# Attention of one layer of a graph network: operands of the product of probabilities and values exchanged

**Profiler page.** One profiled execution on the slowest core, in us unless ns is written; L12 is line 12 of the kernel. 1 busy time (PEld: TensorE's weight loads), 2 busy tenths in 40 slices (PEclk: granted clock), 3 DMA queues, 4 the chain that ended last, 5 costly groups with the idle time before them and its releaser, 6 DMA issues.

```text
span 4383.9 us, 132374 instructions
## 1 busy us (share of the span) xinstructions
PE 4290.7 (98%) x48414; PEld 3770.2 (86%) x48414; DVE 3017.6 (69%) x5638; ACT 3118.7 (71%) x5770; POOL 1179.9 (27%) x1227
## 2 busy tenths in 40 slices
PE   8999999999999999999999999999999999999999
PEld 7888888888888888888888888888888888888887
DVE  5648966489564895648956489564886648866498
ACT  5837968379683896738967389673896739867398
POOL 5324310244102431024310243102431024301243
PEclk9999999999999999999999999999999999999999
DMA  6423122131221312203123031230312303113031
GB/s 206 171 81 89 43 72 75 69 89 47 73 90 50 95 40 73 110 31 94 41 72 123 22 91 52 60 134 18 86 59 57 134 15 83 63 53 134 21 80 61
DMA packets 107234, 334.99 MB, mean 76 GB/s; under 512 B 20336, under 2 KB 38896, under 8 KB 103152
## 3 DMA queue, kind: packets, MB, share of 16 engines
q1 hardware_dynamic: 93600, 284.82, 20.3%
q0 software_dynamic: 13008, 41.71, 3.5%
HBM read 233.26 MB, written 30.28 MB: 60 GB/s over the span
## 4 chain that ended last, share of the span: by engine, by line
PE 52%; issue 36%; POOL 7%; DVE 2%; SPq 1%; DMA 1%; ACT 1%; POOLq 0%; DVEq 0%; ACTq 0%
PE ps L1323 16%; PE ps L1369 11%; PE ps L1231 8%; PE ps L1172 4%; PE ps L1174 4%; PE ps L1173 4%; PE ps L1251 2%; POOL stat L582 2%; PE ps L1282 2%; SPq L454 1%; POOL O L866 1%; POOL X L851 1%; POOL X L862 1%; POOL stat L580 1%; DMA arena<-arena 1%
## 5 line engine op out<-in xcount | busy, mean ns | idle before, releaser
L1123 DVE CUSTOM_DVE_ANT_0 T<-ps,A 128x1024 f32<-128x1024 f32 x1184 | 1413.0, 1220 | 262.8 <-PE ps L1251 262.0
L1005 ACT ACTIVATE T<-T,nmax 128x1024 f32<-128x1024 f32 x1264 | 1458.5, 1158 | 68.1 <-DVE nmax L1123 68.1
L997 ACT COPY PT<-ps 128x512 f32<-128x512 f32 x1280 | 745.1, 583 | 225.1 <-PE ps L1282 146.2
L1369 PE MATMUL ps<-PT,V 128*48 128x128 f32 (+1 forms) x20480 | 875.5, 274 | 0.0
L1369 PEld LDWEIGHTS ps<-PT,V 128*48 128x48 f32 (+1 forms) x20480 | 758.6, 115 | 84.5 <-issue 67.8
L1323 PE MATMUL ps<-ident,T 128*128 128x128 f32 x6016 | 792.5, 275 | 8.0 <-ACT PT L997 7.0
L1323 PEld LDWEIGHTS ps<-ident,T 128*128 128x128 f32 x6016 | 687.0, 140 | 125.0 <-issue 40.6
L580 POOL TENSOR_TENSOR stat<-stat,small 128x1 f32<-128x1 f32 x256 | 68.8, 269 | 2337.8 <-ACT V L1013 1719.0
L1137 DVE COPY PT<-ps 128x512 f32<-128x512 f32 x832 | 571.5, 687 | 115.5 <-PE ps L1323 110.9
L1231 PE MATMUL ps<-arena 96*128 96x512 f32 x1536 | 547.4, 437 | 15.3 <-DVE nmax L1123 15.0
L1251 PE MATMUL ps<-arena 48*128 48x512 f32 x3072 | 440.8, 409 | 0.3
(11 more groups left out here) (132 smaller groups left out, 6799.0 us busy)
## 6 DMA issues: line engine op xcount, KB each, us to landing
arena<-split_ff SPq DMA_DIRECT2D x96, 768.0 KB, 15.1
A<-in_adj SPq DMA_DIRECT2D x120, 512.0 KB, 3.6
wqk<-split_qk SPq DMA_DIRECT2D x96, 384.0 KB, 5.0
wv<-split_v SPq DMA_DIRECT2D x16, 1152.0 KB, 7.1
X<-in_x SPq DMA_DIRECT2D x72, 192.0 KB, 3.5
arena<-stg SPq DMA_DIRECT2D x208, 64.0 KB, 2.4
out<-O SPq DMA_DIRECT2D x64, 192.0 KB, 1.9
arena<-arena SPq DMA_DIRECT2D x80, 128.0 KB, 4.6
```

Source lines behind the costliest of these rows:

```text
L997: nc.scalar.copy(*pt_half(l, i, 0)).then_inc(pt_evacA, 1)
L1005: nc.scalar.activation(t_slot(l, s), t_slot(l, s), ACT.Exp, bias=nmax[:, t, h:h + 1], scale=-1.0, accum_out=rsum[:, t, h:h + 1]).then_inc( ...
L1123: nc.vector.tensor_tensor_reduce(t_slot(l, s).rearrange("p (a n) -> p a n", a=2), ps[:, 2 * (s % 2):2 * (s % 2) + 2, :], adj_rows(l, t).re ...
L1369: mm = pe.matmul(ps[j * vc:j * vc + HD[l], 7, at:at + P], V[:, k, v_cols(l, s2 % HEADS[l])], PT[:, pt_slot(s2), k, :], start=(k == 0), sto ...
```

**Starting point.**

| What | Value |
|---|---|
| time, median of 3 runs | 4392.68 us (4391.96 to 4393.85) |
| profiled execution, its own time | 4385.77 us |
| its span in the trace | 4383.9 us |
| granted TensorE clock, mean of the span | 0.998 |
| TensorE busy (matmuls) | 4290.7 us, 98% |
| weight loads busy | 3770.2 us, 86% |
| VectorE busy | 3017.6 us, 69% |
| ScalarE busy | 3118.7 us, 71% |
| GpSimd busy | 1179.9 us, 27% |

**Computes.**

```python
scores = jnp.einsum('bhqd,bhkd->bhqk', q, k) * scaling
scores = scores + attn_bias[:, None, :, :]
attn = jax.nn.softmax(scores, axis=-1)
ctx = jnp.einsum('bhij,bhjd->bhid', attn, v)
ctx = ctx.transpose(0, 2, 1, 3).reshape(b, n, d)
attn_out = ctx @ wo + bo
x = _rmsnorm(x + attn_out, alpha1, gamma1)
ff = jax.nn.silu(x @ w1 + b1) @ w2 + b2
x = _rmsnorm(x + ff, alpha2, gamma2)
```

**Change tried.** In the first layer the probabilities (`PT`, 128 x 128) are stationary and the 48 columns of a head's `V` move. The result has the queries on the partitions and is written straight to columns 48 x (step mod 4) of bank 7. The copy to `OT`, `turn_rows` and their semaphore `ob_half` are gone for the first layer. VectorE's multiply reads the four heads as 192 adjoining columns and waits for `ob_ready`, which is now signalled by the first transpose of the step after the turn's last group; for the last turn it waits for `pv_ready`. The second layer computes as before, with the semaphore counts adapted.

```diff
--- before.py
+++ after.py
@@ -30,7 +30,6 @@
 HEADS = (8, 12)
 HD = (D // HEADS[0], D // HEADS[1])
 GROUP = (2, 4)
-VCOL = (64, 32)
 RMS_EPS, LN_EPS = 1e-6, 1e-5
 MASKED = -9e15
 BIG = 3.0e38
@@ -283,7 +282,6 @@
         pt_evacB = [sem("pt_evacB_vector"), sem("pt_evacB_scalar")]
         pv_ready = sem("pv_ready")
         ot_evac = sem("ot_evac")
-        ob_half = sem("ob_half")
         ob_ready = sem("ob_ready")
         recip_ready = sem("recip_ready")
         norm_done = sem("norm_done")
@@ -969,13 +967,11 @@
                     n = STEPS[l]
                     for i in range(-2, n + GROUP[l] + 2):
                         g = copied_at(l, i)
-                        if g is not None:
-                            pairs = TURN // GROUP[l]
-                            act.wait_ge(pv_ready, b * NGROUP + GROUP0[l] + pairs * (g + 1))
-                            if g >= 2 // pairs:
-                                act.wait_ge(ob_ready, b * NTURN + TURN0[l] + g + 1 - 2 // pairs)
-                            dst = OT[:].rearrange("p a q -> p (a q)")[:, 0:2 * P] if l == 0 else OT[:, g % 2, :]
-                            nc.scalar.copy(dst, ps[:, 7, 0:pairs * P]).then_inc(ot_evac, 1)
+                        if l == 1 and g is not None:
+                            act.wait_ge(pv_ready, b * NGROUP + GROUP0[l] + g + 1)
+                            if g >= 2:
+                                act.wait_ge(ob_ready, b * (NTURN - 1) + TURNS[0] - 1 + g - 1)
+                            nc.scalar.copy(OT[:, g % 2, :], ps[:, 7, 0:P]).then_inc(ot_evac, 1)
                         if i == n:
 
                             for k in range(KT):
@@ -1092,17 +1088,20 @@
 
 
                     n = STEPS[l]
-                    G, hd, vc = GROUP[l], HD[l], VCOL[l]
+                    G, hd = GROUP[l], HD[l]
                     for i in range(-AHEAD, n + 1 + max(G, NORM_LAST[-1])):
                         g = scaled_at(l, i)
                         if g is not None:
 
                             t, h0 = g * TURN // HEADS[l], g * TURN % HEADS[l]
                             dve.wait_ge(recip_ready, b * NTURN + TURN0[l] + g + 1)
-                            dve.wait_ge(ob_ready, b * NTURN + TURN0[l] + g + 1)
+                            if l == 0 and g == TURNS[0] - 1:
+                                dve.wait_ge(pv_ready, b * NGROUP + GROUPS[0])
+                            else:
+                                dve.wait_ge(ob_ready, b * (NTURN - 1) + l * (TURNS[0] - 1) + g + 1)
                             nc.vector.tensor_tensor(
                                 O[:, t, h0 * hd:(h0 + TURN) * hd].rearrange("p (h d) -> p h d", h=TURN),
-                                ps[:, 7, 0:TURN * vc].rearrange("p (h d) -> p h d", h=TURN)[:, :, 0:hd],
+                                ps[:, 7, 0:TURN * hd].rearrange("p (h d) -> p h d", h=TURN),
                                 rsum[:, t, h0:h0 + TURN].unsqueeze(2).to_broadcast([P, TURN, hd]),
                                 ALU.mult).then_inc(norm_done, 1)
                         for s in scores_at(l, i):
@@ -1253,18 +1252,6 @@
                         if c == NC - 1 and p == 2:
                             mm.then_inc(scores_ready, 1)
 
-            def turn_rows(b, g, j):
-
-
-                at = slice(64 * j, 64 * j + 64)
-                if j == 0:
-                    wait_alone(pe, ot_evac, b * NTURN + g + 1)
-                else:
-                    wait_alone(pe, ob_half, b * TURNS[0] + g + 1)
-                for a in range(2):
-                    mm = pe.transpose(ps[:, 7, a * P + 64 * j:a * P + 64 * j + 64], OT[at, a, :], ident[at, at])
-                mm.then_inc((ob_half, ob_ready)[j], 1)
-
             def turn_step(b, i):
 
 
@@ -1281,6 +1268,9 @@
                         at = slice(64 * j, 64 * j + 64)
                         mm = pe.transpose(ps[:, t_bank(i, j), k * 64:(k + 1) * 64],
                                           t_slot(0, i)[at, k * P:(k + 1) * P], ident[at, at])
+                        if (k, j) == (0, 0) and i % TURN == 1 and i > TURN:
+
+                            mm.then_inc(ob_ready, 1)
                         if k == QT - 1:
                             mm.then_inc(pt_ready, 1)
 
@@ -1294,7 +1284,7 @@
                         project(b, l, n)
 
 
-                    n, G, vc = STEPS[l], GROUP[l], VCOL[l]
+                    n, G = STEPS[l], GROUP[l]
                     pe.wait_ge(proj_done, b * 2 * PROJ + l * PROJ + 1 + max(last_in_bank(l, VLATE, a) for a in range(4)))
                     for i in range(-AHEAD, n + G + 2):
                         s = i + AHEAD
@@ -1328,13 +1318,11 @@
                         g = copied_at(l, i)
                         if l == 0 and i >= 0:
                             for c in range(NC):
-                                if g is not None:
-                                    turn_rows(b, g, c)
                                 if s < n and s % 2 == 0:
                                     pair_scores(b, s, c)
                         elif g is not None:
 
-                            pe.wait_ge(ot_evac, b * NTURN + TURN0[l] + g + 1)
+                            pe.wait_ge(ot_evac, b * TURNS[1] + g + 1)
                             pe.transpose(ps[:, 7, 0:P], OT[:, g % 2, :], ident[:]).then_inc(ob_ready, 1)
                         if i == n:
 
@@ -1362,13 +1350,19 @@
                                 pe.wait_ge(norm_done, b * NTURN + TURN0[l] + g // pairs)
                             else:
                                 pe.wait_ge(proj_done, b * 2 * PROJ + (l + 1) * PROJ)
-                            at = g % pairs * P
-                            for k in range(QT):
-                                for j in range(G):
-                                    s2 = g * G + j
-                                    mm = pe.matmul(ps[j * vc:j * vc + HD[l], 7, at:at + P],
-                                                   V[:, k, v_cols(l, s2 % HEADS[l])],
-                                                   PT[:, pt_slot(s2), k, :], start=(k == 0), stop=(k == QT - 1))
+                            if l == 0:
+
+                                for s2 in range(g * G, (g + 1) * G):
+                                    at = s2 % TURN * HD[0]
+                                    for k in range(QT):
+                                        mm = pe.matmul(ps[:, 7, at:at + HD[0]], PT[:, pt_slot(s2), k, :],
+                                                       V[:, k, v_cols(0, s2 % HEADS[0])], start=(k == 0), stop=(k == QT - 1))
+                            else:
+                                for k in range(QT):
+                                    for j in range(G):
+                                        s2 = g * G + j
+                                        mm = pe.matmul(ps[j * HD[1]:(j + 1) * HD[1], 7, 0:P], V[:, k, v_cols(1, s2 % HEADS[1])],
+                                                       PT[:, pt_slot(s2), k, :], start=(k == 0), stop=(k == QT - 1))
                             mm.then_inc(pv_ready, 1)
 
                     def last_banks_read():
```

**Forecast.** TensorE was taken to bound the first layer's queries-by-keys half. From 4392.7 us, +30 for weight loads and -64 for the removed copy and transposes gave 4359, rounded to 4360 us; range 4320 to 4430.

**Outcome.**

| | before | changed |
|---|---|---|
| median of 4 runs | 4392.32 us | 5550.26 us |
| lowest to highest | 4388.16 to 4393.85 | 5498.39 to 5560.49 |
| span of the profiled execution | 4383.9 us | 5495.3 us |
| granted TensorE clock, mean of the span | 0.998 | 0.856 |
| TensorE busy | 4290.7 us, 98% | 5390.5 us, 98% |

The account below looks back on a forecast made before the run.

Parts of the forecast that it names:

- What bounds the stage: First layer's queries-by-keys half: TensorE sets the pace, busy 24.76 of 25 us, against ScalarE 22.12 and VectorE 16.10.
- Which part of the new instruction sets the pace: First layer's new product instructions: the stream shrinks from 54 to 41 ns, so the weight load should set the pace.
- What the load costs: First layer's product: 58 ns per pair of loads, from 64-row transposes; 256 groups grow from 1.74 to 1.86 us, +30 us.
- The clock: TensorE in the first layer's attention: granted clock read as 1.00 before the change; no term for any fall.
- What goes: OT copy on ScalarE and four transposes in each of 128 turns: 0.5 us saved per turn, -64 us.
- The strongest way to the other side: First layer's product: full fp32 load slower, 81 ns an instruction, +221 us, 4550 us; slower by over 0.2%: chance 0.28.

**Why the prediction was wrong.**

The forecast was 4360 us, 0.7% faster, in a range up to 4430. Measured were 5550.26 us, 26% slower. The main cause is the load of the stationary operand. With all 128 columns of the fp32 probabilities stationary, each of the first layer's product instructions costs 113 ns, the time of its load, although it streams only 48 columns; the forecast had 58 ns. That alone is some 476 us. And because the array is without a stream for most of the time between instructions, TensorE's clock falls to half for most of this stage, for which the forecast had no term: that is another 728 us. With 128 columns streamed under the same loads the clock stays up. So two steps of the forecast failed, and the second is the larger. The account, in medians:

| step | time | difference |
|---|---|---|
| kernel before (7 runs) | 4391.3 us | |
| copy and transposes back taken out, products as before (result left unturned) | 4346.3 us | -45 us |
| products exchanged, no turn, but 128 columns moved instead of 48: the clock holds | 4822.5 us | +476 us |
| products exchanged, no turn, 48 columns moved: the change | 5550.3 us | +728 us |

The traces bear out both large steps. From the second to the third kernel the busy time of the first layer's products rises from 500.3 to 981.8 us, 481.5 us, and the span by 481.3. From the third to the fourth, products rise by 351 us (981.8 to 1333.3), scores by 208 (416.9 to 624.5) and the stage's transposes by 122 (352.1 to 474.3), 681 in all, against 671 in the span of the profiled execution, the fastest of four. Half of the price of the clock thus falls on instructions that the change leaves alone.

- **What bounds the stage.** The forecast had TensorE set the pace in the first layer's attention. Right, before and after: it is busy for 25.00 of 25 us in the changed kernel.
- **Which part of the new instruction sets the pace.** The forecast had a short stream, 41 ns, and the weight load setting the pace. Right: with 128 columns moved instead of 48, a group of 32 instructions took 3.84 us instead of 3.77. The stream costs next to nothing as long as it is shorter than the load.
- **What the load costs: the first step that failed.** It was taken from the transposes of this stage, which load 64 rows by 128 columns 58 ns a pair, and gave +30 us for 256 groups of 32 instructions. The product's load takes 113 ns: 32 x (113 - 54) ns x 256 = +483 us, and 4393 - 64 + 483 = 4812 us, next to the 4822.5 measured with 128 columns moved, where the clock held. With 64 columns loaded the distance was 59 ns; with 64 rows instead of 128 it stayed at 112. So the product's load costs its columns, about 0.9 ns each, with 128 rows as with 64. The kernel with 64 columns loaded took 4371.9 us (one run; it leaves out half of the queries in the product): with the assumed price of 58 ns nearly met, the forecast of 4360 us is met within 12 us. The product before loaded 48 columns, some 43 ns at that rate, which hid under 54 ns of stream, so its own rows didn't show the price. The Trainium skill ("TensorE: Matmul & The Clock Gate", section "LDWEIGHTS (loading the stationary operand)") has the load at columns/1.2 ns whatever the rows, an estimate of 107 ns for 128; the products' 112 to 115 agree, the half-height transposes' 58 ns a pair don't. By that rule the estimate is 32 x (107 - 54) ns x 256 = +434 us: a forecast of slower. And the old trace had a nearer bound than the one taken: the second layer's transposes load all 128 rows by 128 columns. TensorE's timeline of the kernel before:

```profile
401.21 1.09 PE L1323 MATMUL ps<-ident,T 128*128 128x128 f32 x8
...
402.61 1.04 PE L1323 MATMUL ps<-ident,T 128*128 128x128 f32 x8
```

These start every (1.09 - 0.275)/7 = 116 or (1.04 - 0.275)/7 = 109 ns. They also move 128 columns, so it isn't shown that the load sets this pace; but as a bound it would have put the forecast at 4780 to 4840 us, an estimate from these rows.

- **The clock: the second step that failed, and the larger.** The forecast kept the old trace's 1.00 without a term or a reason; it was worth 728 of the 1158 us. The granted clock fell to 0.50, the lower level of 1.2 GHz, after the first groups of the stage, while the page showed TensorE without a gap. It held in both kernels in which the stream filled most of the time between instructions: 128 columns moved (0.993 over the span), and half of the columns loaded (0.994). It fell further with half the rows (0.815 against 0.856). That more work draws the clock down is thereby excluded in this stage. Exactly which measure of activity the chip goes by is not settled by these runs.
- **What goes.** The copy and the transposes back, which turn the result of two groups, were put at -64 us. The mechanism was right and the size too large: alone it brings 45 us. A turn's period shortened by 0.59 us, but the stage of the first batch by 7.7 us and not by 16 x 0.59; that is some 62 us in 8 batches, of which 22.5 came back as stalls of about 3.5 us at the head of the next batch.
- **The strongest way to the other side.** A slower whole-height load was named, at 81 ns, a price worked out from no row, and 4550 us, with a chance of 0.28 for slower. It was right in part: the load is slower, but not by its height; the price was too small, and there was no clock in it.

**What to carry to other kernels.**

Before exchanging the operands of an fp32 product, compare the columns loaded per instruction with the columns moved: the side with the longer stream should move, since the load is free only while it hides under a stream, and its price must come from a load of the same kind and the full size, not from a half-height transpose. A product that loads much and streams little can also lower TensorE's clock for the whole stage while the busy share stays at 98%, so read the granted clock and the mean of untouched instructions, not the busy line. Here what was worth having was the smaller half: doing without the turn saved 45 us, and the exchange that made it possible cost 27 times that.

**What the runs showed of the hardware.**

- An fp32 product's instruction with 128 stationary columns starts every 113 to 115 ns at full clock, with 48 or 128 columns moved; with 64 stationary columns and 48 moved every 59 ns.
- The transposes of fp32 data reload a row group of 64 rows by 128 columns every 58 ns, about half of what the product of the same height needs (112 ns).
- TensorE's clock stood at 0.50 in the changed kernel for mostly 26 to 28 us at a time (first from about 78 to 104 us) while its matmuls were back to back, went back to 1.00 for some 10 us or less, and fell again, in every batch. With 80 surplus columns streamed in each product instruction it hardly fell at all (0.993 over the span).
- In all five kernels without the turn, the changed one among them, TensorE's first product of the next batch started about 3.5 us late, 7 times, with no wait that the profile shows (24.5 to 25.7 us in all); in the kernel before it was 2.3 us in all. The cause is open.
